# Graph attention kernel: sorted columns in blocks of 64 instead of 128, and the matmuls of a step on four 64x64 tiles of TensorE

## The chip, the cores and the metric

One core of one Trainium2 chip. The metric is the device time of one execution in microseconds. TensorE is called PE, VectorE DVE, ScalarE ACT, GpSimd POOL and SyncE SP, as in the profile.

## The reference

```python
def gnn(X, A, W, a):                       # X 2048x128, A 2048x2048, W 128x128
    XW = X @ W
    s_col, s_row = XW @ a[0, :128], XW @ a[0, 128:]
    Z1 = leaky_relu(s_row[:, None] + s_col[None, :], 0.01)
    den = exp(Z1)
    num = A @ den
    att = where(num != 0, den / where(num != 0, num, 1.0), 0.0)
    return A @ (att @ XW)
h = maximum(layernorm(x), 0.0)
return x + gnn(h, adj, W, a)
```

All tensors are f32. `exp(leaky_relu(s + c))` is the larger of two products, each of a factor of the row and a factor of the column, so where it is known which side is larger, a column of `A @ den` is a weighted sum of columns of A that is shared by many columns ("carries").

## The kernel before, in words

N = 2048 nodes, T = 16 tiles of 128. The columns are sorted by their score c; sorted columns make 16 blocks of 128. A node i needs its den worked out element by element only in the one block in which its threshold -s_i falls; for all other blocks its share is in the carries.

Preparation. SP loads the 16 rows of 128 of adj into a ring of four (`ring`, L252), PE turns each with 16 transposes (`turn_adj`, L390), ACT copies them to `big` (L652), which holds A transposed, in two halves h of 1024 of the index i. SP stores both halves to DRAM (`adj_t`, `store_piece` L262): half 0 after the eighth row, half 1 paced by the loop. DVE compares scores to get the rank of each column (L877 to L893), then the block and the step of each node (L903 to L989), in small operations on 16 tiles x 16 blocks that each wait for the one before. `carries` (L506) multiplies `big` with `carry_w`, 32 columns of weights, in four column tiles of PE; ACT copies the result and stores it behind `adj_t` with four DMAs (`store_carries`, L714). `w_sorted` (the column factor in sorted order) is made by a small matmul, and `node_sorted`, with which POOL gathers the rows of XW in sorted order (`gather_xw`, L343), one gather each second step; ACT scales them (`scale_xw`, L744).

The loop has 64 steps, 32 for each half h. A step holds up to R = 126 nodes of one block, and the last two of the 128 rows are the carries of the block that begins. For step g:

- POOL gathers 128 rows of `adj_t[h]`, 1024 wide, into one of 8 half slots of the ring (`gather`, L348); rows that a step does not use are skipped by their index. It waits until the slots of step g - 8 are done.
- ACT makes `den` (L727), 128x128: one Relu with scale and bias per partition, on the part of `w_bc` that the block number, read from memory at run time, names. It runs five steps ahead.
- PE multiplies them (`slots`, L546): two calls of 512 columns into two PSUM banks, double buffered against `add`.
- DVE adds the 128x1024 result into the block's part of `big` (`add`, L991), each add waiting for the one before.

When a block's last step is done, it is finished in three pieces: ACT takes the reciprocal (`inverse`, L748: Square, Ln, Exp, each on 128x1024, each waiting for the one before), DVE multiplies (`scale` L1003 into a buffer, `att` L1014 back into `big`), and PE adds the product with the block's rows of XW (`product`, L561: 2 calls of 512 columns, K = 128) to the sums in PSUM. `scale_step`, `att_step` and `product_step` (L82 to L89) fix in which step each block has its turn: every second step from step 16 in the first half, and every step from 48 in the second. SP reloads A over each used part, half of a row tile at a time (`reload`, L280), when `att_used` says so.

The order on each engine is written out by hand (L606 to L646 for PE, L776 to L806 for ACT, L1032 to L1057 for DVE). At some steps PE also turns the last two rows (`H1_TURN`), spreads `w_sorted` and the row scores over the partitions (`W_BC_AT`, `ROWS_AT`), and makes the carries of half 1 (`H1_CARRIES`, steps 6 to 13, two tiles a step), which ACT stores at step 14 and then waits for at step 15 (L792).

Tail. The sums of a half are copied (`copy_sums`, L761), turned (`turn_sums`, L575), scaled (`scale_sums`, L1021) and multiplied with A (`final`, L584): for each of 4 column groups c, 8 calls on the sums of half 0 (`final(c, 0)`) and 8 on those of half 1 (`final(c, 1)`), 128x128x512. `final(c, 0)` for c = 2, 3 needs the parts of `big` that the second half still uses, so all of them stand behind the loop, the first four between the last products. Then `turn_product`, an add of x, and the store.

Every f32 matmul call is two PE instructions in the profile.

Of the kernel before, what the change touches and what calls it, by code (L numbers as in the profile page):

```python
# [13 lines left out]
ALU = mybir.AluOpType  # L14
# [7 lines left out]
P = 128  # L22
# [12 lines left out]
def build_gnn(nc, x, adj, w, a, out):  # L35
# [10 lines left out]
    R = P - 2  # L46

    S = (N + R * T) // R
    assert S == 2 * T

# [12 lines left out]
    STEPS = 2 * S  # L63
    BLOCKS = 2 * T

    Q = H // 4
    LAG = 5
    XW_LEAD = 9
# [6 lines left out]
    ROW_EXP_AT = 6  # L75
    H1_CARRIES = {6 + k: (2 * k, 2 * k + 1) for k in range(T // 2)}
    H1_CARRIES_AT = 14

    def last_slot(e):
        return e // T * S + T + e % T  # L80

    def scale_step(e):  # L82
        return 2 * e + T if e < T else S + e

    def att_step(e):
        return scale_step(e) + 2

    def product_step(e):
        return scale_step(e) + LAG  # L89

# [4 lines left out]
    with ExitStack() as ctx:  # L95
# [6 lines left out]
        adj_t = [nc.dram_tensor(f"adj_t{h}", (N + 2 * T, H), F32, kind="Internal").ap() for h in range(2)]  # L102
        adj_t_rows = [v[0:N, :].rearrange("(t p) i -> p t i", p=P) for v in adj_t]
        xw_dram = nc.dram_tensor("xw_dram", (N, FO), F32, kind="Internal").ap()
# [15 lines left out]

        x_sb = reg_w[:, :].rearrange("p (t f) -> p t f", f=P)
        lo_square = reg_w[:, 0:N // 2].bitcast(BF16).rearrange("p (t r) -> p t r", r=P)
        node_in = reg_w[:, CH:CH + T * T].bitcast(BF16).rearrange("p (k t n) -> p k t n", t=T, n=T)
        lo_hot = reg_w[:, N // 2:N].bitcast(BF16).rearrange("p (t r) -> p t r", r=P)
        pick_step = reg_sq[:, 0:3 * T * S].rearrange("p (t n) -> p t n", n=3 * S)
# [5 lines left out]
        squares = [reg_sq[:, k * H:(k + 1) * H] for k in range(2)]  # L131
        scaled = [reg_n[:, k * H:(k + 1) * H] for k in range(2)]
# [3 lines left out]
        def temp(*shape):  # L136
# [5 lines left out]
            assert used[0] <= N  # L142
            v = reg_n[:, at:at + n]
# [8 lines left out]
        iota_step = sb("iota_step", [P, S])  # L152
        iota_tile = sb("iota_tile", [P, T])
        iota_one = sb("iota_one", [P, T])
        node = sb("node", [P, T])
        node_skip = sb("node_skip", [P, T])
        prow = sb("prow", [P, 1])
        row_flag = sb("row_flag", [P, 4])
# [5 lines left out]
        neg_gp = sb("neg_gp", [P, T])  # L164
        w_nat = sb("w_nat", [P, T])
        w_rest = sb("w_rest", [P, T])
        w_split = sb("w_split", [P, WSORT, T], BF16)
        slot_gp = sb("slot_gp", [P, S])
        slot_np = sb("slot_np", [P, S])
        w_sorted = sb("w_sorted", [P, T])  # L170
        w_inv = sb("w_inv", [P, T])
        node_sorted = sb("node_sorted", [P, T], U32)
# [906 lines left out]
```

## Time and profile before

| | us |
|---|---|
| median of 3 runs | 347.01 (346.46 to 350.33) |
| profiled execution, its own time | 346.12 |
| its span, first to last instruction | 344.4 |

PE is busy 316.4 us, DVE 217.3, ACT 193.2, POOL 96.6; the mean granted PE clock is 0.978. A matmul's busy time overlaps that of its neighbours, so the length of a stretch of calls is read from the chain of waits or from start to start, not from the mean of one. A row of the timeline has the start, the length (of the whole run of instructions where it has an x with a number over 1), engine, line, operation, shapes, and in brackets the idle time before it with what ended it. DVE and ACT instructions overlap the next by up to 0.1 us.

### The profile page before, as it was taken

The page shows a single profiled execution, that of the slowest core. Times are in us where ns is not written, and L with a number is a line of the kernel's source. Part 1 is how long each engine was busy: PE and PEld are TensorE (multiplying, and loading weights), DVE is VectorE, ACT ScalarE, POOL GpSimd, SP SyncE. Part 2 cuts the span into 40 slices and gives each one's busy share as a digit, 9 for nine tenths or more (in the row PEclk, how much of TensorE's full clock was granted, in tenths as well). Part 3 has the DMA queues.
Part 4 walks back from the last instruction along what each step waited for, and adds up shares of the span by engine and source line. Part 5 has one row for each costly group of instructions (what it writes and reads, how often), then busy time and mean ns, then how long its engine had stood idle before and what let it go on. Part 6 is the DMA issues. An engine that isn't in the chain of part 4 may idle for free.

```text
span 344.4 us, 4769 instructions
## 1 busy us (share of the span) xinstructions
PE 316.4 (92%) x1532; PEld 168.2 (49%) x1532; DVE 217.3 (63%) x318; ACT 193.2 (56%) x297; POOL 96.6 (28%) x107
## 2 busy tenths in 40 slices
PE   8998987749999997899999999999899699999995
PEld 4998975645663332344444444334333244444442
DVE  5879969811444448899898898999999800000001
ACT  1669977043454217998877873999998700010000
POOL 2001004032675457566544453541000000000000
PEclk9999999886999999999999999999999899999998
DMA  8999999974899971258998733204736211121012
GB/s 273 420 314 386 372 416 417 416 260 173 305 412 415 403 263 32 72 149 298 311 322 269 236 117 132 69 2 155 273 123 220 88 61 61 63 71 50 10 50 61
DMA packets 28333, 73.53 MB, mean 213 GB/s; under 512 B 6547, under 2 KB 13077, under 8 KB 26261
## 3 DMA queue, kind: packets, MB, share of 16 engines
q1 hardware_dynamic: 16132, 53.55, 41.4%
q0 software_dynamic: 9728, 18.37, 15.9%
q10 hardware_dynamic: 2448, 1.31, 1.4%
q8 instruction: 12, 0.20, 0.2%
q14 instruction: 13, 0.10, 0.1%
HBM read 70.32 MB, written 19.14 MB: 260 GB/s over the span
## 4 chain that ended last, share of the span: by engine, by line
PE 77%; DMA 7%; DVE 6%; issue 4%; ACT 3%; ACTq 1%; DVEq 1%; POOLq 0%
PE ps L558 28%; PE ps L591 17%; PE ps L571 14%; PE ps L386 6%; PE ps L511 4%; PE ps L458 3%; DMA ring<-in_adj 2%; DVE big L999 2%; DMA adj_t<-den_now 2%; DMA adj_t<-reg_sq 1%; ACTq L719 1%; DMA ring<-adj_t,slot_idx 1%; PE ps L404 1%; PE ps L451 1%; PE ps L397 1%
## 5 line engine op out<-in xcount | busy, mean ns | idle before, releaser
L558 PE MATMUL ps<-ring,den_now 128*128 128x512 f32 x256 | 122.6, 610 | 10.7 <-DMA ring<-adj_t,slot_idx 5.3
L999 DVE SCALAR_TENSOR_TENSOR big<-big,goes_on,ps 128x1024 f32 x64 | 81.8, 1277 | 43.6 <-PE ps L558 43.3
L359 POOL DMA_INDIRECT ring<-adj_t,slot_idx x64 | 70.9, 1108 | 80.8 <-PE ps L558 51.7
L558 PEld LDWEIGHTS ps<-ring,den_now 128*128 128x128 f32 x256 | 45.6, 192 | 75.0 <-issue 70.5
L591 PE MATMUL ps<-big,row_bc 128*128 128x512 f32 x128 | 58.0, 609 | 5.0 <-issue 3.7
L571 PE MATMUL ps<-big,table 128*128 128x512 f32 x128 | 60.0, 593 | 0.0
L755 ACT ACTIVATE reg_sq<-big 128x1024 f32<-128x1024 f32 x32 | 33.7, 1052 | 16.5 <-DVE big L1018 11.1
L741 ACT ACTIVATE den_now<-reg_w,slot_np,slot_gp 128x128 f32 x64 | 30.7, 484 | 21.0 <-PE ps L558 11.5
L591 PEld LDWEIGHTS ps<-big,row_bc 128*128 128x128 f32 x128 | 24.6, 195 | 35.8 <-issue 34.3
L1010 DVE SCALAR_TENSOR_TENSOR reg_n<-row_bc,w_inv,big 128x1024 f32<-128x1024 f32 x32 | 41.0, 1282 | 1.5
L1018 DVE TENSOR_TENSOR big<-reg_n,reg_sq 128x1024 f32<-128x1024 f32 x32 | 39.0, 1218 | 2.2 <-ACT reg_sq L759 2.2
L656 ACT COPY big<-ps 128x512 f32<-128x512 f32 x64 | 32.5, 624 | 13.8 <-PE ps L386 13.7
L571 PEld LDWEIGHTS ps<-big,table 128*128 128x128 f32 x128 | 24.4, 190 | 30.5 <-issue 30.3
L757 ACT ACTIVATE reg_sq<-reg_sq,eps_col 128x1024 f32<-128x1024 f32 x32 | 36.7, 1148 | 1.0
L759 ACT ACTIVATE reg_sq<-reg_sq 128x1024 f32<-128x1024 f32 x32 | 33.8, 1057 | 1.0
L386 PE MATMUL ps<-ident,ring 128*128 128x128 f32 x256 | 31.8, 279 | 2.4 <-ACT big L656 1.3
L386 PEld LDWEIGHTS ps<-ident,ring 128*128 128x128 f32 x256 | 28.9, 144 | 4.6 <-issue 3.1
L1025 DVE TENSOR_TENSOR row_bc<-ps,p_nat 128x1024 f32<-128x1024 f32 x2 | 2.4, 1220 | 33.6 <-PE ps L580 33.6
L1056 DVE TENSOR_TENSOR ring<-ps,ring 128x512 f32<-128x512 f32 x4 | 2.8, 692 | 28.0 <-PE ps L602 28.0
L765 ACT COPY ring<-ps 128x512 f32<-128x512 f32 x2 | 1.2, 585 | 33.0 <-PE ps L571 33.0
L344 POOL DMA_INDIRECT table<-xw_dram,node_sorted x16 | 18.0, 1122 | 4.9 <-issue 2.7
L806 ACT COPY ring<-ps 128x512 f32<-128x512 f32 x4 | 2.3, 585 | 28.9 <-PE ps L591 28.9
(177 smaller groups left out, 210.8 us busy)
## 6 DMA issues: line engine op xcount, KB each, us to landing
ring<-in_adj SPq DMA_DIRECT2D x16, 1024.0 KB, 7.9
adj_t<-big SPq DMA_DIRECT2D x16, 1024.0 KB, 16.9
big<-adj_t SPq DMA_DIRECT2D x32, 512.0 KB, 4.0
reg_w<-in_x SPq DMA_DIRECT2D x2, 512.0 KB, 4.5
xw_dram<-table ACTq DMA_DIRECT2D x1, 1024.0 KB, 8.2
ring<-adj_t,slot_idx POOLq DMA_INDIRECT x64, 5.5
out<-ring SPq DMA_DIRECT2D x4, 256.0 KB, 2.3
table<-xw_dram,node_sorted POOLq DMA_INDIRECT x16, 4.8
```

The source lines that it names most:

```text
L359: nc.gpsimd.indirect_dma_start(out=half_slots[k], out_offset=None, in_=adj_t[h], in_offset=bass.IndirectOffsetOnAxis(ap=slot_idx[:, s:s + ...
L386: last = nc.tensor.transpose(ps[:, C + g, k * P:(k + 1) * P], ring[:, r % RING, t * P:(t + 1) * P], ident[:])
L558: nc.tensor.matmul(ps[:, b + c, :], den_now[:, k, :], half_slots[k][:, c * CH:(c + 1) * CH], start=True, stop=True).then_inc(num_done, 1)
L571: nc.tensor.matmul(ps[:, C + h * HC + c, :], table[:, J, 0:FO], half_of(h, J, c * CH, CH), start=(J == 0), stop=(J == T - 1), skip_group_c ...
L591: last = nc.tensor.matmul(ps[:, c, :], att_sum[:, t, :], half_of(c // HC, t, c % HC * CH, CH), start=(t == 0), stop=(t == T - 1))
L656: nc.scalar.copy(big[:, g * G:(g + 1) * G, r * P:(r + 1) * P], ps[:, C + g, :].rearrange("p (k i) -> p k i", k=G)).then_inc(adj_sb, 1)
L755: nc.scalar.activation(sq, half_of(h, J), ACT.Square).then_inc(squared, 1)
L757: nc.scalar.activation(sq, sq, ACT.Ln, bias=eps_col[:, 1:2]).then_inc(logged, 1)
L759: nc.scalar.activation(sq, sq, ACT.Exp, scale=-1.0).then_inc(recip_ok, 1)
L999: V.scalar_tensor_tensor(out=part, in0=part, scalar=goes_on[:, s:s + 1], in1=ps[:, b:b + HC, :].rearrange("p b n -> p (b n)"), op0=ALU.mul ...
L1010: V.scalar_tensor_tensor(out=scaled[e % 2], in0=row_bc[:, h * H:(h + 1) * H], scalar=w_inv[:, J:J + 1], in1=half_of(h, J), op0=ALU.max, op ...
L1018: V.tensor_tensor(half_of(h, J), scaled[e % 2], squares[e % 2], ALU.mult).then_inc(att_ok, 1)
```

## The change

Blocks are 64 columns wide (B), so there are NB = 32 of them. A step is a pair of half-steps of 62 nodes and two carry rows each: rows 0 to 63 of a slot belong to one half-step and rows 64 to 127 to the next. A half has HS = 65 half-steps in PAIRS = 33 steps, so the loop has 66 steps. The result of a half-step is 64 columns x 1024, and it lies as 128 partitions x 512: the two 512-wide halves of i are the two column tiles.

```diff
-    R = P - 2
-    S = (N + R * T) // R
+    B = P // 2
+    NB = N // B
+    R = B - 2
+    HS = NB + N // R
+    PAIRS = (HS + 1) // 2
-    STEPS = 2 * S
-    BLOCKS = 2 * T
+    STEPS = 2 * PAIRS
+    BLOCKS = 2 * NB
-    H1_TURN = {0: T - 2, 1: T - 1}
+    H1_TURN = {0: T - 1}
-    ROWS_AT = {4: ((0, 7), (1, 4)), 5: ((2, 5), (3, 7))}
-    H1_CARRIES = {6 + k: (2 * k, 2 * k + 1) for k in range(T // 2)}
-    H1_CARRIES_AT = 14
+    ROWS_AT = {4: (0, 7), 5: (1, 4)}
+    H1_CARRIES = {12 + k: (k,) for k in range(T)}
+    H1_CARRIES_AT = 28
+    SCATTERED_EARLY = 12
+    FINAL_FROM = 55
+    FINAL_UNITS = 2
+    PARTIAL_AT = {FINAL_FROM + (c + 1) * T // 2 // FINAL_UNITS: c for c in range(HC)}
+    def last_half(e):
+        return e // NB * HS + min(e % NB + HS - NB, HS - 1)
+    def inverse_at(e):
+        if e < NB:
+            return PAIRS // 2 + 1 + e
+        return PAIRS + max((e % NB + HS - NB) // 2, PAIRS // 2)
+    def scale_at(e):
+        return inverse_at(e) + 1
+    def product_at(e):
+        return inverse_at(e) + 3
```

SP loads XW in sorted order twice over (for partitions 0 to 63 and 64 to 127), in three parts, the first after four pieces of half 1 are stored, and reloads A by whole rows:

```diff
+            def load_xw(k, first, n):
+                for q in range(2):
+                    sp.dma_start(xw_parts[k][q * B:(q + 1) * B, :, :],
+                                 xw_sorted[first * B:(first + n) * B, :].rearrange("(b j) f -> j b f", j=B)
+                                 ).then_inc(xw_loaded[k], 16)
-                sp.dma_start(half_of(h, t), adj_t[h][t * P:(t + 1) * P, :]).then_inc(reloaded[h][t], 16)
+            def reload(h, k):
+                t = h * (T // 2) + k // 2
+                sp.dma_start(half_of(h, k), adj_t[k % 2][t * P:(t + 1) * P, :]).then_inc(reloaded[h][k], 16)
```

POOL scatters XW by rank, two tiles ahead of `sort_in`, ten behind it and four behind `gather(3)`; `gather_xw` and `node_in` are gone:

```diff
+            def scatter(t):
+                nc.gpsimd.indirect_dma_start(
+                    out=xw_sorted, out_offset=bass.IndirectOffsetOnAxis(ap=rank_int[:, t:t + 1], axis=0),
+                    in_=table[:, t, 0:FO], in_offset=None).then_inc(xw_scattered, 16)
```

PE:

```diff
-                    for q in range(4):
-                        last = nc.tensor.matmul(ps[q * 2 * T:(q + 1) * 2 * T, bank, 0:Q], carry_w[:, t, :],
-                                                half_of(h, t, q * Q, Q),
+                    for q in range(2):
+                        last = nc.tensor.matmul(ps[q * B:(q + 1) * B, bank, :], carry_w[:, t, :],
+                                                half_of(h, t, q * CH, CH),
...
+            turn_adj(T - 2)
...
-                for c in range(HC):
-                    nc.tensor.matmul(ps[:, b + c, :], den_now[:, k, :], half_slots[k][:, c * CH:(c + 1) * CH],
-                                     start=True, stop=True).then_inc(num_done, 1)
+                for r in rows_of(g):
+                    own = slice(r * B, (r + 1) * B)
+                    for c in range(HC):
+                        last = nc.tensor.matmul(ps[c * B:(c + 1) * B, b + r, :], den_now[own, k, 0:B],
+                                                half_slots[k][own, c * CH:(c + 1) * CH], start=True, stop=True)
+                    last.then_inc(num_done, 1)
```

(`turn_adj(T - 2)` stands ahead of the loop.) `product(e)` now runs once for each of 64 blocks, and the finals are units of one call:

```diff
-                    nc.tensor.matmul(ps[:, C + h * HC + c, :], table[:, J, 0:FO],
-                                     half_of(h, J, c * CH, CH),
+                    own = slice(c * B, (c + 1) * B)
+                    nc.tensor.matmul(ps[:, C + h * HC + c, :], xw_of(b)[own, :], part_of(h, b)[own, :],
...
+            def final_first(c, t):
+                pe.wait_ge(reloaded[0][2 * t + c // HC], 16)
+                last = nc.tensor.matmul(ps[:, C + c % HC, :], att_sum[0][:, t, :], adj_t_at(t, c),
+                                        start=(t == 0), stop=(c < HC and t == T // 2 - 1), skip_group_check=True)
+            def final_last(c):
...
+                for _ in range(FINAL_UNITS if g >= FINAL_FROM else 0):
+                    final_first(*units[f])
+                    f += 1
```

ACT:

```diff
+                if r == T - 4:
+                    for t in range(T):
+                        nc.scalar.mul(table[:, t, 0:FO], table[:, t, 0:FO], w_nat[:, t:t + 1]).then_inc(xw_scaled, 1)
...
+                for r in rows_of(g):
+                    own = slice(r * B, (r + 1) * B)
+                    b = nc.scalar.value_load(block_int[r * B:r * B + 1, m:m + 1], min_val=0, max_val=NB - 1)
+                    nc.scalar.activation(den_now[own, k, 0:B], w_bc[own, bass.ds(b * B, B)], ACT.Relu,
+                                         bias=slot_np[own, m:m + 1], scale=slot_gp[own, m:m + 1]).then_inc(den_ok, 1)
-                if e >= 2:
-                    act.wait_ge(att_ok, e - 1)
+                if e >= 4:
+                    act.wait_ge(att_ok, e - 3)
```

DVE, the order in a step:

```diff
+                for r in range(2):
+                    if r < len(now):
+                        scale(now[r])
+                    if r in rows_of(g):
+                        add(g, r)
+                    if r < len(now):
+                        att(now[r])
```

`inverse`, `scale` and `att` work on 128x512 parts; `scale` writes in place, and there are four buffers for the squares. The small DVE operations between the rank and the slots work on 16 tiles x 32 blocks (`wide` on 33 x 32), with some more of them for pairs, and the XW rows are scaled by ACT ahead of the scatter rather than behind the gather. In the tail, the first parts of the product for c = 0, 1 are kept in SBUF (`partial`, copied by ACT in steps 59 and 63) and added by DVE; those for c = 2, 3 stay in PSUM.

## Rows read from the trace of the kernel before

**Rows 1.** Page, part 1: busy us, share of the span, instructions.

```profile
PE 316.4 (92%) x1532; PEld 168.2 (49%) x1532; DVE 217.3 (63%) x318; ACT 193.2 (56%) x297; POOL 96.6 (28%) x107
```

**Rows 2.** Windows: busy time and count by engine, PEclk, DMA share, GB/s.

```profile
100.00:105.00 5.00, 5.00 (x33) 1.77 (x36) 1.46 (x2) 3.36 (x4) 3.90 (x4) 1.00 1.03 415
240.00:260.00 20.00, 18.73 (x43) 7.58 (x42) 19.38 (x17) 18.27 (x21) 0.00 (x0) 1.00 0.53 189
```

**Rows 3.** Groups: busy us, mean ns of one, idle before.

```profile
L558 PE MATMUL ps<-ring,den_now 128*128 128x512 f32 x256 | 122.6, 610 | 10.7 <-DMA ring<-adj_t,slot_idx 5.3 <-DVE big L999 5.1
```

**Rows 4.** Timeline of DVE in the loop's second half; two adds.

```profile
219.19 1.27 DVE L999 SCALAR_TENSOR_TENSOR big<-big,goes_on,ps 128x1024 f32 x1
220.38 1.22 DVE L1018 TENSOR_TENSOR big<-reg_n,reg_sq 128x1024 f32<-128x1024 f32 x1
221.71 1.28 DVE L1010 SCALAR_TENSOR_TENSOR reg_n<-row_bc,w_inv,big 128x1024 f32<-128x1024 f32 x1
222.91 1.28 DVE L999 SCALAR_TENSOR_TENSOR big<-big,goes_on,ps 128x1024 f32 x1
...
131.34 2.70 DVE L999 SCALAR_TENSOR_TENSOR big<-big,goes_on,ps 128x1024 f32 x2
```

**Rows 5.** Timeline of ACT in the loop's second half; three dens.

```profile
218.08 1.04 ACT L755 ACTIVATE reg_sq<-big 128x1024 f32<-128x1024 f32 x1
219.16 1.15 ACT L757 ACTIVATE reg_sq<-reg_sq,eps_col 128x1024 f32<-128x1024 f32 x1
220.34 1.06 ACT L759 ACTIVATE reg_sq<-reg_sq 128x1024 f32<-128x1024 f32 x1
221.30 0.48 ACT L741 ACTIVATE den_now<-reg_w,slot_np,slot_gp 128x128 f32 x1
221.69 1.06 ACT L755 ACTIVATE reg_sq<-big 128x1024 f32<-128x1024 f32 x1
...
72.96 1.77 ACT L741 ACTIVATE den_now<-reg_w,slot_np,slot_gp 128x128 f32 x3 [0.17 <-issue]
```

**Rows 6.** Groups by form: 512-wide instructions.

```profile
L694 ACT COPY row_bc<-ps 128x512 f32<-128x512 f32 x4 | 2.3, 586 | 1.0 <-PE ps L458 0.9
...
L957 DVE TENSOR_TENSOR den_now<-reg_n,iota_step 128x512 f32<-128x512 f32 x1 | 0.7, 686 | 0.0
```

**Rows 7.** Tiled warm-up's weight loads (timeline); the chain of waits.

```profile
4.42 2.67 PEld L404 LDWEIGHTS ps<-den_now 64*64 64x64 f32 x48 [0.18 <-issue]
...
101.69 1.00 PE ps L511 x16
102.69 1.91 PE ps L558 x4
```

**Rows 8.** Preparation: timeline, chain of waits, DMA issues.

```profile
55.01 7.11 PE L511 MATMUL ps<-big,reg_n 128*32 128x256 f32 x128
...
62.59 4.64 ACTq L719 DMA_DIRECT2D adj_t<-den_now  x4
...
73.27 1.26 POOL L359 DMA_INDIRECT ring<-adj_t,slot_idx  x1 [12.29 <-DMA adj_t<-den_now]
...
78.01 3.75 PE ps L558 x4
...
adj_t<-den_now ACTq DMA_DIRECT2D x4, 32.0 KB, 6.9
adj_t<-reg_sq ACTq DMA_DIRECT2D x4, 32.0 KB, 3.4
```

**Rows 9.** DVE's last att (timeline); chain of waits, tail.

```profile
274.57 1.22 DVE L1018 TENSOR_TENSOR big<-reg_n,reg_sq 128x1024 f32<-128x1024 f32 x1 [1.00 <-ACT reg_sq L759]
...
304.56 3.45 PE ps L571 x8
...
308.67 0.67 PE ps L580 x4
...
310.65 14.00 PE ps L591 x32
```

More of the change, by code:

```diff
@@ L141, in temp, with early @@
             used[0] += n
[L142 to L143 removed]
+            assert used[0] <= 3 * N // 4
+            v = row_bc[:, at:at + n]
+            if len(shape) == 2:
+                v = v.rearrange("p (a b) -> p a b", b=shape[1])
+            return v
+        early_used = [3 * N // 4]
+        def early(*shape):
+            n = 1
+            for d in shape:
+                n *= d
+            at = early_used[0]
+            early_used[0] += n
+            assert early_used[0] <= N
+            v = row_bc[:, at:at + n]
             if len(shape) == 2:
@@ L491, in _ @@
             pe.wait_ge(bound_in_ok, 1)
-            nc.tensor.matmul(ps[:, 1, 0:T], ones[:], bound_in, start=True, stop=True).then_inc(bound_done, 1)
+            nc.tensor.matmul(ps[:, 1, 0:NB], ones[:], bound_in, start=True, stop=True).then_inc(bound_done, 1)
             pe.wait_ge(shorts_ok, 2)
@@ L974, in _ @@
+            dve.wait_ge(sorted_done, 1)
+            link(V.tensor_reduce(w_sorted[:], ps[:, 1, 0:WSORT * NB].rearrange("p (k n) -> p n k", n=NB), AX_X, ALU.add))
+            pairs = w_sorted[:, :].rearrange("p (t k) -> p t k", k=2)
+            for k in range(2):
+                V.tensor_copy(w_pair[k * B:(k + 1) * B, :], pairs[k * B:(k + 1) * B, :, k]).then_inc(w_pair_ok, 1)
+            link(V.tensor_tensor(wide, by_block(first_step, PAIRS), by_tile(iota_half[:], NB), ALU.is_equal))
             link(V.tensor_reduce(begins[:], wide, AX_X, ALU.add))
@@ new lines, in _ @@
+            link(V.tensor_scalar(half, block_of[:], 0.5, -0.25, ALU.mult, ALU.add))
+            link(V.tensor_scalar(half, half, MAGIC, None, ALU.add))
+            link(V.tensor_scalar(half, half, MAGIC, None, ALU.subtract))
+            link(V.scalar_tensor_tensor(out=half, in0=half, scalar=float(N // CH - 2), in1=block_of[:], op0=ALU.mult,
+                                        op1=ALU.add))
+            link(V.tensor_scalar(block_at[:], half, float(CH), None, ALU.mult))
+            for k in range(2):
+                if k:
+                    link(V.tensor_scalar(first_step, first_step, float(PAIRS), None, ALU.subtract))
+                link(V.tensor_tensor(wide_on, by_block(first_step, PAIRS), by_tile(iota_pair[:], NB), ALU.is_equal))
+                part = goes_on[:, k * PAIRS:(k + 1) * PAIRS]
+                link(V.tensor_reduce(part, wide_on, AX_X, ALU.add))
+                V.tensor_scalar(part, part, -1.0, 1.0, ALU.mult, ALU.add).then_inc(goes_on_ok, 1)
@@ new lines, in _, with add @@
+            V.reciprocal(w_inv[:], w_sorted[:]).then_inc(w_inv_ok, 1)
+            def add(g, r):
+                h, m = g // PAIRS, g % PAIRS
+                i = halves(g) + r
+                bank = g % 2 * HC + r
+                at = V.value_load(block_at[r * B:r * B + 1, m:m + 1], min_val=0, max_val=(T - 1) * N + CH)
+                if i:
+                    dve.wait_ge(num_added, i)
+                dve.wait_ge(num_done, i + 1)
+                part = big_flat[:, bass.ds(at + h * H, CH)]
+                V.scalar_tensor_tensor(out=part, in0=part, scalar=goes_on[:, 2 * m + r:2 * m + r + 1],
+                                       in1=ps[:, bank, :], op0=ALU.mult, op1=ALU.add).then_inc(num_added, 1)
```

581 lines of the change are left out of this document (292 added, 289 removed).

## The prediction, made before the changed kernel was run

> **What bounds the kernel now.** I read the page's busy shares first [rows 1]: PE 92%, DVE 63%, ACT 56%, so the kernel looks bound by PE. The share is an average over stages, so the table by stage came next [rows 2]: in 240 to 260 us DVE is busy 19.38 of 20 us and ACT 18.27, PE 18.73, so the second part of the loop already hangs on all three. The group of the slots' matmuls [rows 3] says what PE waited for: of 10.7 us in front of the slots, 5.3 for one gather and 5.1 for DVE. Then I took one step of the second half from the timeline, DVE and ACT apart [rows 4, 5], and the chain of waits for the start and the tail of the kernel [rows 8, 9]. The kernel has three parts: up to the first slots at 78.0 us; a loop of 64 steps; and, from DVE's last att of the loop (274.57 + 1.22 = 275.8 [rows 9]), a tail of 69 us in which almost only PE works (finals, 14.00 us for 32 instructions, and the last products) to the end at 344.4.
>
> **The two kinds of time.** On PE one f32 instruction of 512 columns takes 0.43 us in a stream (3.45 us for 8, 14.00 for 32 [rows 9]) and each matmul call is two, so 0.86. On DVE, start to start, a step of the second half is add 1.19, att 1.33, scale 1.20, 3.72 together [rows 4]. On ACT it is Square 1.08, Ln 1.18, Exp 0.96, den 0.39, 3.61 [rows 5]. So PE (1.72 slots, 1.72 product = 3.44) is not what the second half's steps last: halving the slots' PE time cannot shorten them.
>
> **The change, part by part.**
> Slots. 64 steps of 2 calls (1.72) become 66 steps of four 64x64 tiles. That such tiles run together is shown by the tiled warm-up at the start [rows 7]: 48 weight loads, one for each 64x64x256 instruction, in 2.67 us, so four per 0.22 us, where one instruction of 256 columns alone would take 0.215. With 512 columns I take 0.455 for four, so 0.91 a step. The bounds are 0.86 and 3.44 (no overlap); the row is next to the lower.
> The Trainium skill, "TensorE: Matmul & The Clock Gate", Part 3, gives 3.07 times for four row tiles; by that a step would be 1.12 and the late sum 2 us longer. The row above shows 3.9 times, and with a margin I stay by it.
> Change of tile shape. Slots (64x64), product (64x128) and final (128x128) now follow one another. In the loop of before, slots after carries take 1.91 and eight carry calls 1.00 [rows 7], where 1.72 and 0.86 would be the pure streams: 0.33 for two changes of shape, 0.165 each.
> The Trainium skill, "TensorEngine Tiling (Array Packing)", Key Properties, says that changing the tiling mode drains the array. The 0.33 agrees. If changes were free, the sum would be 340.4 and not 347.0.
> Product. Two calls of 128 rows become, for each of 64 blocks, two calls of 64 rows in different halves of the array. If the pair runs together it is 0.87 a block, 56 us in all as before. If not, 1.72 (a rival).
> DVE. 130 adds, 64 scales, 64 atts of 512 columns. A 512-wide tensor-tensor takes 0.686 [rows 6], against 1.22 for 1024, so a half-wide instruction saves 0.53 and not 0.62: add 0.66, scale 0.67, att 0.80, and a second add 0.66 to 0.75. One step with one block is 2.8, with two blocks 4.25. Two adds in a row wait for one another: two of 1024 took 2.70 where one takes 1.28, so 1.42 apart [rows 4]; 512 wide gives 0.89. Reading the block number from memory ahead of each add is taken as hidden beneath the instruction before it, as it is now (an add starts 1.20 behind a scale of 1.28).
> ACT. Square, Ln, Exp of 512: the copy of 512 takes 0.586 [rows 6], so start to start I take 0.62, 0.71, 0.55. Bounds are half of the 1024's (0.54, 0.59, 0.48) and 0.68, 0.78, 0.64. The dens double, 64 to 130, and a quarter of the elements does not make them cheaper: three dens in a row took 1.77 with 0.49 for the last, 0.64 apart [rows 5], the block number's load between them. Behind an Exp of 0.6 the first is no longer covered either. So Exp to den 0.64, den to den 0.64, den to Square 0.36.
> One-block step: 0.64 + 0.64 + 0.36 + 0.62 + 0.71 = 2.97. Two-block step: 2.97 + 0.55 + 0.62 + 0.71 = 4.85. ACT, not DVE, now sets the steps: this takes the place of PE.
>
> **The sum, in the profiled execution's time.**
> Start. The carries begin at 55.0, when their weights are ready, and take 7.11 [rows 8]. Blocks double, so eight DVE operations on 16 x 16 arrays grow to 16 x 32: seven at about 0.27 (512 x 1.04 ns less 256 x 1.04), a strided reduce 0.45, the two weights 0.83 more each, the rank's copy 0.2: 4.4 later, 59.4. The carries' 64-wide columns run two at a time, not four: 16 x 2 x 0.43 = 13.8 (with the transition to 73.2). Copy 0.6; two DMAs issued at 1.16 each (4.64 for four), the last landing 3.4 to 6.9 after its issue, by the carries of either half [rows 8]; I take 4.5, nearer to the second half's: 79.5. Gather 0.9 later, first data 4.7 after that (73.27 to 78.01): slots begin at 85.2 against 78.0. The node index chain (twice as wide, four more small steps) is ready near 77.5 and hides behind it, as do the last but one row's turning and 12 of the scatters; on POOL 16 scatters replace 16 gathers of XW of the same size. If the carries were no longer, that chain alone would still cost about 5.
> First stage, steps 0 to 16. The first slots run at the lower clock (3.75 for what takes 1.72 later [rows 8]), then row 15 is turned: slots 1 at 89.6. POOL issues four gathers and four scatters at 1.3 before gather 4 (one took 1.26 [rows 8]): 90.9, landing near 97, 3 us later than the slots would take it. Then 8 steps at 1.8 (two adds) and 5 at 1.95 (0.91 slots, 0.87 carries, 0.17 a change): 123.
> Middle, inverses 0 to 31, one a step: 32 x 2.97 + 1.9 for the carries' copy and two DMA issues = 97, to 220.1; the DVE work behind it 1.5: 221.6.
> Late. Inverse 32: 1.9; four two-block steps 19.4; copying the sums 1.2; DVE behind it 2.0: 246.1, when the first final can start. From here PE has 10 slots (9.1), 25 products (21.8), 32 half-finals calls (27.5) and 40 changes of shape (6.6): 65.0, a little above ACT's pace. So 311.3 at the turning of the last sums.
> Tail. From that point before (308.67) to the end, 35.7 [rows 9]; the same work follows: 347.0. The half of the finals that moved into the loop (27.5 of PE) is the gain that pays for all this: the tail behind DVE's last att, 69 before, is about 42.
> 347.0 + 1.7 around the span = 348.7 beside the profiled 346.1; the median of the runs is 0.9 above that one, so I forecast 349.5: no change that counts, with a lean to slower.
>
> **Rivals.**
> (a) ACT is not the bound, faster. If narrow ACT instructions cost in proportion (0.54, 0.59, 0.48), a step is 2.7 and DVE's 2.75 decides: 7 less in the middle, 2 late, 2 more at the start from the lower landing time: 338.5. For it: no row shows Square, Ln or Exp at 512, only a copy. Against it: the 0.64 between dens, which no width changes, and ACT's 18.27 of 20 in 240 to 260 with the wide ones [rows 2].
> (b) DMA in the first stage, slower. At 100 to 105 us the queues carry 415 GB/s at share 1.03 [rows 2] with steps of 2.9 us. With steps of 1.8 the gathers (264 KB each) and the second half's stores (1 MB per two steps) ask for 435. If gathers and not stores are held back, 17 steps at 2.3 give 8.5 more: 358. It decides as soon as a gather takes over 10 us from issue to landing. Against it: stores can lag to step 25 with nobody waiting, and PE waited for one gather only, the first, in the slots' row [rows 3].
> (c) The product's pairs run one behind the other. The middle stays near 3, but 25 products after 246 cost 0.86 each more: 371. The tiled warm-up has pairs over rows too, hence 0.05.
>
> **Numbers.** Measurement tells 1% from no change, 3.5 us. Forecast case 0.43 (own range 343 to 356), (a) 0.35, (b) 0.17, (c) 0.05. Of the forecast case 0.24 lies within 1% of 347, 0.18 above it and 0.01 below. Faster 0.36, same 0.24, slower 0.40. The range, 333 to 360, takes (a) with DVE's bound a little lower and (b), and leaves (c) out.
>
> **What the profile of the changed kernel would show.** Slots begin near 85; the carries at the start take near 13.8; the first Square at 512 columns stands near 123; between 130 and 215 ACT is busy over 95% and PE under 80%; dens are 0.64 apart; DVE adds near 0.75 each; the slots' four tiles take 0.91 a step; late PE is full; the last turn_sums near 311. I am wrong if ACT idles in the middle (then (a)), if slots wait for gathers in 90 to 120 (then (b)), or if a product takes 1.7 (then (c)).

## The result: 384.2 us, slower by a tenth, where 349.5 was forecast

| | before | after |
|---|---|---|
| median of the runs | 346.84 us | 384.22 us (383.25 to 384.58) |
| span of the profiled execution | 344.4 | 381.5 |
| ratio, 95% interval | | 1.105 (1.097 to 1.112) |

The forecast, its range (333 to 360) and its first sign were wrong. The page of the changed kernel, parts 1 and 4:

```profile
PE 308.8 (81%) x1764; PEld 131.5 (34%) x1764; DVE 259.2 (68%) x471; ACT 242.2 (63%) x458; POOL 96.1 (25%) x109
...
PE 50%; ACT 21%; DVE 9%; issue 8%; DVEq 5%; ACTq 4%; DMA 2%
```

PE's busy time fell a little against [rows 1], and yet it is no longer what the kernel hangs on: only half of the chain that ended last is PE's (77% before). 9% of it stands on DVEq and ACTq, the queues of the two engines, where nothing counts as busy; before it was 2%. A share of the chain is not yet what its removal gains; the experiments below measure that.

The landmarks of the two sums, side by side (us, profiled execution; the steps are the prediction's):

| step of the sum | forecast | measured |
|---|---|---|
| the carries at the start begin, last | 59.4, 13.8 | 60.3, 13.9 |
| first slots | 85.2 | 88.0 |
| first Square | 123 | 138.9 |
| one middle step | 2.97 | 3.52 |
| first final | 246.1 | 280.5 |
| from there to the last sums' turning | 65.0 | 65.3 |
| from there to the end | 35.7 | 35.7 |

The steps up to the slots' first gather came within 1 us, and those behind the first final within 0.3. The 34 us came in between: 2.8 ahead of the first slots, 13.1 in the first stage, 18.5 in the middle. The first Square, and the first and the last finals of the loop (timeline of ACT, chain of waits):

```profile
138.87 0.63 ACT L838 ACTIVATE reg_sq<-big 128x512 f32<-128x512 f32 x1 [3.86 <-DVE big L1101]
```

```profile
280.54 1.91 PE ps L666 x4
...
340.47 5.35 PE ps L666 x12
```

The timeline of ACT in a middle step shows where (start, length, engine, line, operation, and in brackets the idle time before it):

```profile
180.03 0.63 ACT L842 ACTIVATE reg_sq<-reg_sq 128x512 f32<-128x512 f32 x1
180.84 0.44 ACT L828 ACTIVATE den_now<-reg_w,slot_np,slot_gp 64x64 f32 x1 [0.18 <-issue]
181.68 0.43 ACT L828 ACTIVATE den_now<-reg_w,slot_np,slot_gp 64x64 f32 x1 [0.40 <-issue]
182.14 0.63 ACT L838 ACTIVATE reg_sq<-big 128x512 f32<-128x512 f32 x1
182.80 0.72 ACT L840 ACTIVATE reg_sq<-reg_sq,eps_col 128x512 f32<-128x512 f32 x1
183.56 0.63 ACT L842 ACTIVATE reg_sq<-reg_sq 128x512 f32<-128x512 f32 x1
```

Exp to den is 0.81 (0.64 forecast), den to den 0.84 (0.64), den to Square 0.46 (0.36). "Issue" ahead of both dens says that the engine waited for no other engine. What stood ahead of it is the read of the block number. Its instructions are not counted as busy, so they have no row in the groups; asked for by line, from 150 to 250 us, they are (duration in ns: least/median/most; L1095 and L827 are the reads of after, L993 and L740 those of before):

```profile
L1095 DVEq TENSOR_LOAD <-block_at x56: 322/523/544, 150.2 to 249.8; - x56
L827 ACTq TENSOR_LOAD <-block_int x55: 288/452/482, 150.9 to 247.8; - x55
```

```profile
L993 DVEq TENSOR_LOAD <-block_int x34: 298/304/316, 150.0 to 248.9; - x34
L740 ACTq TENSOR_LOAD <-block_int x33: 271/276/287, 151.2 to 246.8; - x33
```

Each read takes 0.52 and 0.45 us where it took 0.30 and 0.28 before, and there are 130 on each engine and not 64. In the first stage (DVE's timeline and the reads at 95 to 118 us, of after):

```profile
98.09 0.75 DVE L1101 SCALAR_TENSOR_TENSOR big<-big,goes_on,ps 128x512 f32 x1 [1.42 <-issue]
100.40 0.75 DVE L1101 SCALAR_TENSOR_TENSOR big<-big,goes_on,ps 128x512 f32 x1 [1.56 <-PE ps L619]
102.66 0.75 DVE L1101 SCALAR_TENSOR_TENSOR big<-big,goes_on,ps 128x512 f32 x1 [1.51 <-issue]
...
122.20 0.75 DVE L1101 SCALAR_TENSOR_TENSOR big<-big,goes_on,ps 128x512 f32 x1 [0.29 <-DVE big L1101]
123.24 0.75 DVE L1101 SCALAR_TENSOR_TENSOR big<-big,goes_on,ps 128x512 f32 x1 [0.29 <-DVE big L1101]
```

```profile
L1095 DVEq TENSOR_LOAD <-block_at x13: 515/1729/1864, 94.7 to 117.9; - x13
```

Two adds are 2.3 us apart around 100 us and 1.03 around 122. Followed instruction by instruction, the chain of waits between two adds of after is all queue:

```profile
95.92 0.75 DVE big L1101
96.67 0.93 DVEq L1095
97.60 0.04 issue
97.63 0.19 DVEq L1095
...
98.00 0.05 DVEq L1101
98.04 0.05 issue
98.09 0.75 DVE big L1101
```

The load starts with the add before it (its part beyond the add's end is the 0.93) and is followed by 0.5 us of register work, an assertion and waits (97.60 to 98.09). So an add can follow another after load + 0.51: 0.52 + 0.51 = 1.03, as measured when the queues are quiet; 1.73 + 0.51 = 2.24 with traffic, against 2.3. On ACT it is load + 0.38: 0.45 + 0.38 = 0.83. The kernel before paid the same 0.30 + 0.51 = 0.81, beneath an instruction of 1.2. The slow loads of the first stage were there as well (1.0 to 1.6), beneath steps of 2.9 us that were PE's.

PE's clock changed as well. Waiting for the adds, PE was granted a clock of 0.50, the lower of its two levels, from 106 to 124 us, where the kernel before had 1.00. Slots took 2.05 us there and not 1.0. It is a consequence more than a cause: of the chain from 94 to 126 us only 3.2 us are slots, the rest is DVE, its queue and "issue". From 126.2 us to the first Square the chain is PE's alone, at full clock: six pairs of slots and carries, 2.1 us each where 1.95 was forecast.

### The profile page after: what moved, and what is told of

It reads as the page before. It is cut to its first block, busy times and chain, and to the rows that moved or that the text cites. A ratio compares the mean times of both kernels' runs of the same rounds, so it can differ in the third digit from the quotient of the medians.

```text
span 381.5 us, 6230 instructions
## 1 busy us (share of the span) xinstructions
PE 308.8 (81%) x1764; PEld 131.5 (34%) x1764; DVE 259.2 (68%) x471; ACT 242.2 (63%) x458; POOL 96.1 (25%) x109
## 4 chain that ended last, share of the span: by engine, by line
PE 50%; ACT 21%; DVE 9%; issue 8%; DVEq 5%; ACTq 4%; DMA 2%
PE ps L666 8%; PE ps L619 8%; PE ps L637 8%; PE ps L677 7%; ACT reg_sq L840 6%; ACT reg_sq L838 6%; PE ps L576 6%; DVE big L1101 5%; PE ps L451 5%; ACT den_now L828 4%; DVEq L1095 4%; ACT reg_sq L842 3%; ACTq L827 3%; DMA ring<-in_adj 2%; PE ps L469 1%
## 5 line engine op out<-in xcount | busy, mean ns | idle before, releaser
L1101 DVE SCALAR_TENSOR_TENSOR big<-big,goes_on,ps 128x512 f32 x130 | 97.1, 747 | 43.8 <-PE ps L619 20.3
L619 PE MATMUL ps<-ring,den_now 64*64 64x512 f32 x520 | 80.6, 683 | 53.7 <-DVE big L1101 46.2
L828 ACT ACTIVATE den_now<-reg_w,slot_np,slot_gp 64x64 f32 x130 | 56.8, 437 | 49.6 <-issue 46.9
L1111 DVE SCALAR_TENSOR_TENSOR big<-row_bc,w_inv,big 128x512 f32<-128x512 f32 x64 | 48.0, 750 | 20.6 <-ACT reg_sq L838 20.4
L619 PEld LDWEIGHTS ps<-ring,den_now 64*64 64x64 f32 x520 | 16.2, 142 | 108.9 <-ACT den_now L828 75.3
L840 ACT ACTIVATE reg_sq<-reg_sq,eps_col 128x512 f32<-128x512 f32 x64 | 46.2, 722 | 2.1
L1118 DVE TENSOR_TENSOR big<-big,reg_sq 128x512 f32<-128x512 f32 x64 | 44.2, 691 | 0.9 <-ACT reg_sq L842 0.9
L838 ACT ACTIVATE reg_sq<-big 128x512 f32<-128x512 f32 x64 | 40.0, 624 | 6.5 <-DVE big L1101 4.3
L842 ACT ACTIVATE reg_sq<-reg_sq 128x512 f32<-128x512 f32 x64 | 40.3, 630 | 2.0
L637 PE MATMUL ps<-big,table 64*128 64x512 f32 x128 | 37.7, 687 | 0.0
L637 PE MATMUL ps<-big,reg_n 64*128 64x512 f32 x128 | 34.7, 632 | 0.0
## 6 DMA issues: line engine op xcount, KB each, us to landing
adj_t<-big SPq DMA_DIRECT2D x16, 1024.0 KB, 13.1
```

The source lines that it names most:

```text
L619: last = nc.tensor.matmul(ps[c * B:(c + 1) * B, b + r, :], den_now[own, k, 0:B], half_slots[k][own, c * CH:(c + 1) * CH], start=True, stop ...
L637: nc.tensor.matmul(ps[:, C + h * HC + c, :], xw_of(b)[own, :], part_of(h, b)[own, :], start=(b == 0), stop=(b == NB - 1), skip_group_check ...
L828: nc.scalar.activation(den_now[own, k, 0:B], w_bc[own, bass.ds(b * B, B)], ACT.Relu, bias=slot_np[own, m:m + 1], scale=slot_gp[own, m:m + ...
L838: nc.scalar.activation(sq, part_of(h, b), ACT.Square).then_inc(squared, 1)
L840: nc.scalar.activation(sq, sq, ACT.Ln, bias=eps_col[:, 1:2]).then_inc(logged, 1)
L842: nc.scalar.activation(sq, sq, ACT.Exp, scale=-1.0).then_inc(recip_ok, 1)
```

## The experiments

Each kernel was compared with the kernel before on the same chip. Two rivals of the theory that the reads cost the time were A, that the narrow instructions themselves or their number cost the time, and B, the prediction's rival (b), the gathers.

**1. The reads left out**, on both engines, on ACT alone, on DVE alone (the block number is then fixed and does not follow the data):

```diff
-                    b = nc.scalar.value_load(block_int[r * B:r * B + 1, m:m + 1], min_val=0, max_val=NB - 1)
+                    b = min((2 * m + r) // 2, NB - 1)
...
-                at = V.value_load(block_at[r * B:r * B + 1, m:m + 1], min_val=0, max_val=(T - 1) * N + CH)
+                at = (lambda b: b // 2 * N + b % 2 * CH)(min((2 * m + r) // 2, NB - 1))
```

> The changed kernel with fixed block numbers in place of the reads from memory, on ACT and DVE: half-step i of a half uses block min(i // 2, 31); left out: that the block follows the data. My theory (the reads are what the prediction missed): the dens at the start 8 x 0.38 less, 3 us; the first stage 13 less (adds 0.89 apart, not 1.03 to 2.3); the middle 2.97 a step and not 3.52, 18 less. Sum 34 less, so 350 +- 5 us, the first Square near 123 to 127. Rival A (narrow instructions and twice as many of them cost their own time, the read is hidden): under 5 less, 379 or more. Rival B (the gathers are held back by the stores in the first stage): only the middle falls, 366, and the first Square stays behind 135.

> As before, but fixed block numbers on ACT alone. My theory: the start 3 less; the first stage still held by DVE's reads (two adds 4.5 a step at 96 to 114 us), 0 to 2 less; the middle 3.52 to between 2.97 and 3.2, where DVE with its reads may become the bound: 10 to 18 less. 366 us, between 361 and 371. Rival A: 380 or more.

> As before, but fixed block numbers on DVE alone. My theory: in the first stage ACT's reads (1.6 each at full DMA, with their register work 2.0, so 4.0 for the two of a step) take DVE's place nearly at once: 2 to 5 less; the middle is ACT's and stays at 3.52. 380 us, between 377 and 383. If only DVE's reads held the first stage, 371. Rival A: 384.

Measured: 350.4 us without any (1.013 of before, 1.008 to 1.019), 358.1 without ACT's (1.033, 1.029 to 1.038), 382.4 without DVE's (1.106, 1.100 to 1.112). So 34 of the 37 us are the reads (32 of 36 by the ratios), and rival A falls: 130 dens and adds of the same widths, without reads, cost 34 less, though each lasts as long with its read as without (a den 437 and 431 ns, an add 747 and 744). The parts don't add up, since the engines take each other's place. ACT alone gives 26, more than expected: first Square to first final fell from 141.6 us to 119.7, the whole way to what no reads give (120.3), where I had let DVE hold it at up to 3.2 a step. DVE alone gives 2 at most (nothing by the ratios, 1.106 and 1.105), the two together 34; in the first stage either engine's reads hold it (first Square at 136.2 and 134.4, and at 127.5 without any). In the middle, ACT without reads:

```profile
181.61 0.63 ACT L842 ACTIVATE reg_sq<-reg_sq 128x512 f32<-128x512 f32 x1
182.14 0.88 ACT L828 ACTIVATE den_now<-reg_w,slot_np,slot_gp 64x64 f32<-64x64 f32 x2
183.05 0.63 ACT L838 ACTIVATE reg_sq<-big 128x512 f32<-128x512 f32 x1
183.72 0.72 ACT L840 ACTIVATE reg_sq<-reg_sq,eps_col 128x512 f32<-128x512 f32 x1
184.47 0.63 ACT L842 ACTIVATE reg_sq<-reg_sq 128x512 f32<-128x512 f32 x1
```

The step is 2.86. Exp to den is 0.53 and the second den follows 0.45 behind the first.

**2. Why a read takes 0.52.** All reads from partition 0, `block_int[0:1, m:m + 1]` and `block_at[0:1, m:m + 1]` (the second half-step then works with the first's block):

> The changed kernel with every read from partition 0, where it alternates between partitions 0 and 64 (left out: the second half-step's own block, it takes the first's). If the switch of partition is why a quiet read takes 0.52 on DVE and 0.45 on ACT and not the 0.30 and 0.28 of before: reads fall to 0.30 and 0.28, a den 0.17 earlier each, 0.35 a middle step, 11 us there, 2 to 4 in the first stage, about 370 us. If the switch is not the reason: reads stay at 0.52 and 0.45 and the time at 384.

Measured: 368.0 us (1.064, 1.059 to 1.070), first Square at 133.0. The loads from 150 to 250 us:

```profile
L1095 DVEq TENSOR_LOAD <-block_at x59: 298/307/344, 150.7 to 248.5; - x59
L827 ACTq TENSOR_LOAD <-block_int x59: 271/278/300, 151.3 to 249.8; - x59
```

The alternation between partitions 0 and 64 was the reason. 16 of the 37 us are its (14 by the ratios). The changed kernel itself has a place that agrees: in the middle of the loop the last step of half 0 has one half-step only, so the next read comes from partition 0 a second time, and that one load takes 0.32 on DVE (at 193.5 us) and 0.29 on ACT, the least values of the two rows from 150 to 250 us above.

**3. The kernel before with each read doubled**, the extra one unused: once also from partition 0, once from partition 64.

```diff
+                _ = V.value_load(block_int[64:65, s:s + 1], min_val=0, max_val=T - 1)
                 J = V.value_load(block_int[0:1, s:s + 1], min_val=0, max_val=T - 1)
```

> The kernel before with every block number read twice on ACT and on DVE (the first value unused), all from partition 0. My theory: the second read is hidden wherever an instruction of 1.2 us stands ahead of it (quiet reads 0.30 and 0.28, with the register work 0.5 each), and shows only at 90 to 120 us, where two reads of 1.0 to 1.6 take 3.0 to 3.7 and a step 2.9: 2 to 8 more, 351 us, between 347 and 355. If 64 more reads cost what the change's 66 more seem to cost (34 us by the runs without them): over 370. If nothing shows: 346.

> The kernel before with the second, unused read taken from partition 64, so that the partition switches at every read, as in the changed kernel (both reads from partition 0: 352.4). My theory: quiet reads rise from 0.30 and 0.28 to 0.52 and 0.45 here too; two of them with their register work take 1.5 on DVE and 1.3 on ACT, more than the 1.2 to 1.3 of the instruction ahead, so the steps of the second half, 3.72 on DVE, grow by 0.2 to 0.3: 6 to 9 more than with both from partition 0, 360, between 356 and 364. If it is not the switch but something of the changed kernel's tables: reads stay at 0.30 and the time at 352.

Measured: 352.4 us with both from partition 0 (1.014, 1.008 to 1.020), 366.3 with the alternation (1.054, 1.050 to 1.059). The number of reads is the same. Loads and DVE's timeline with the alternation:

```profile
L994 DVEq TENSOR_LOAD <-block_int x16: 518/525/533, 202.7 to 255.8; - x16
L995 DVEq TENSOR_LOAD <-block_int x17: 514/520/527, 199.7 to 256.7; - x17
```

```profile
238.13 1.28 DVE L1012 SCALAR_TENSOR_TENSOR reg_n<-row_bc,w_inv,big 128x1024 f32<-128x1024 f32 x1
240.04 1.28 DVE L1001 SCALAR_TENSOR_TENSOR big<-big,goes_on,ps 128x1024 f32 x1 [0.62 <-issue]
```

An add begins 1.91 behind a scale and not 1.20 [rows 4], though the scale lasts 1.28: two loads of 0.52 and their register work no longer fit beneath it. With 0.30 each, the add is 1.45 behind the scale. The difference of 0.46, over 32 steps, is the 14 us between the two kernels; I had put it at 0.2 to 0.3, hence 366 and not 360. The switch costs in the kernel before too; that the reads were cheap before was cover and one partition.

**4. Traffic.** Seven of half 1's eight stores fourteen steps later, with the first two parts of XW loaded behind the first store and the third behind the last:

```diff
-                    sp.wait_ge(num_done, halves(2 * k))
+                    sp.wait_ge(num_done, halves(2 * k + STORES_LATER))
```

`STORES_LATER` is 14 and counts steps; the expectations, here and below, call them half-steps by mistake.

> The changed kernel with seven of the eight 1 MB stores of half 1 fourteen half-steps' count (seven steps' pairs) later, so that they run beside the middle and not beside the first stage; all reads stay. My theory: with the queues quiet the reads of steps 3 to 16 fall from 1.0 to 1.8 us back to 0.52 and 0.45, two adds take 2.06 a step and not up to 4.5, the first Square comes at 128 to 131 and not 138.9, and the middle loses little of it again: 376, between 372 and 380. If the reads are slow for another reason than the traffic: 384. If it is the gathers that the traffic holds back: also 376, but with reads still above 1 us.

Measured: 377.4 us (1.088, 1.081 to 1.094), the first Square at 130.5. The loads on DVE at 95 to 118 us:

```profile
L1097 DVEq TENSOR_LOAD <-block_at x21: 514/522/1546, 94.2 to 117.5; - x21
```

21 adds in the time of 13, and a median load of 0.52 and not 1.73: with the stores gone, the loads are quick again. It is not the rate alone. In the changed kernel the queues carry 405 GB/s at 96 to 114 us, while `big` is stored, but 415 at 190 to 200 us as well, while A is reloaded and rows are gathered, and there the loads are quick (the window's row as in [rows 2], then the loads):

```profile
190.00:200.00 10.00, 7.92 (x36) 1.67 (x35) 7.53 (x11) 8.03 (x15) 4.50 (x5) 0.83 1.03 415
L1095 DVEq TENSOR_LOAD <-block_at x5: 322/526/531, 190.0 to 198.4; - x5
```

And in this run, where the delayed stores are issued at 124.7 to 162.6 us, the slow loads moved with them, at 228 GB/s only (124 to 144 us):

```profile
L1097 DVEq TENSOR_LOAD <-block_at x14: 515/620/1105, 123.7 to 143.1; - x14
```

So the slow loads go with the stores from `big` to DRAM. Why is open, and not every store does it: in the changed kernel three more, issued at 127 to 130 us, left them at 0.63 or less. Of the 8.4 us gained at the first Square, 2.8 were lost again in the middle (144.4 from there to the first final, for 141.6).

The same with fixed block numbers, and the copy of the second chunk of `w_bc` moved ahead of the dens:

> Fixed block numbers on both engines (350.4 alone), with the same two edits: the copy ahead of the dens and half 1's stores later. It asks what the traffic costs when no read is there to be slowed. Prediction's rival (b) (gathers held back by the stores): the first Square, 127.5 without reads where 123 was forecast, falls to 122 to 124, and the time to 345, between 342 and 348. If the gathers are not held back: 349 to 351. If the late stores disturb the middle instead: above 352.

Measured: 348.4 us (1.001, 0.997 to 1.005), first Square at 126.8 against 127.5. This is between my numbers and settles little: stores are not what holds the first stage when the reads are gone. What does is mostly one gather. Without reads (350.4), PE and POOL:

```profile
92.16 1.16 PE L523 MATMUL ps<-ident,w_pair 128*128 128x128 f32 x8
100.36 1.13 PE L619 MATMUL ps<-ring,den_now 64*64 64x512 f32 x4 [7.04 <-issue]
```

```profile
89.42 0.96 POOL L399 DMA_INDIRECT xw_sorted<-table,rank_int  x1 [0.31 <-issue]
90.68 1.04 POOL L426 DMA_INDIRECT ring<-adj_t,slot_idx  x1 [0.30 <-issue]
```

Slots 4 wait 7 us for gather 4, which stands behind four scatters. The trace calls the wait "issue" and names no DMA, but the gather, issued at 90.68, landed 9.6 us later, at 100.3, and its slots begin at 100.36; with late stores it landed at 99.6, and they begin at 99.67. No run moved the scatters. Its landing was forecast for 97, 3 us earlier. In the changed kernel it landed at 96.9, as forecast, and slots 4 began at 98.98, behind an add.

**5. Cheaper reads, none left out.** First one read of two registers a step; then everything together, with eight registers for four steps; then two registers with the other two edits. In all three the row of partition 64 is moved to partition 0 by a small DMA:

```diff
-                    b = nc.scalar.value_load(block_int[r * B:r * B + 1, m:m + 1], min_val=0, max_val=NB - 1)
+                    load_all(nc.scalar, int_both[0:1, :, m:m + n], NB - 1, int_regs)
```

> The changed kernel with both block numbers of a step read by one instruction into two registers, from partition 0, on ACT and on DVE; the row of partition 64 comes to partition 0 by one small DMA for each table; no range assertion. If a read costs by the instruction: 0.30 and 0.28 for each pair, the second den 0.45 behind the first, the middle 2.9 a step as without reads, one read of 1.2 to 1.7 a step in the first stage: 355, between 351 and 361. If it costs by the register: two times 0.3, as with every read from partition 0: 366, between 362 and 370. Rival A (the read is hidden, the switch of partition was all): 368.

> All at once: one read of eight registers for four steps, from partition 0; the second chunk of the column factor copied ahead of the dens; half 1's stores fourteen half-steps later. My theory adds up: start 2.8 less, the reads 33 less, the gathers and reads of the first stage undisturbed, 6 less: 342, between 337 and 349. If a read costs by the register, 0.3 each: 360.

> One read of two registers a step (as in the run with one read a step, 360.3), and with it the two other edits of the run with everything: the second chunk of the column factor copied ahead of the dens, half 1's stores fourteen half-steps later. The run with everything missed its 342 (363.8) with first Square at 127.9, as hoped for, but a middle of 130 us; the reads of eight registers took 1.2 us there even when the queues were quiet, up to 3.4 when not, and hold both engines at once. My theory: with two registers the first Square stays near 127 and the middle falls to the 124 of one read a step: 351, between 346 and 356. If the late stores and not the long reads cost the middle: 358 or more.

Measured: 360.3 us (1.037, 1.029 to 1.045), 363.8 (1.051, 1.044 to 1.057) and 358.5 (1.033, 1.028 to 1.038). I missed the second by 22 us and the third by 7. The quiet loads, of two registers and of eight:

```profile
L91 DVEq TENSOR_LOAD <-at_both x11: 504/511/523, 200.2 to 229.7; - x11
```

```profile
L92 DVEq TENSOR_LOAD <-at_both x3: 1256/1264/1268, 202.4 to 226.9; - x3
```

On DVE 0.30 for one register, 0.51 for two, 1.26 for eight: the second costs 0.21, each of the next six 0.13. The Trainium skill, "Runtime: NRT & Kernel Launch", section "Instruction fetch mechanics", puts a TENSOR_LOAD, there one of the program's preamble, at some 200 ns for each register even in bulk. The second register agrees, the further ones here are cheaper (0.75 for six on DVE). The Trainium skill, "DMA: Bandwidth & Descriptors", section "Latency and other measured facts", gives a floor of about 600 ns for a `tensor_load`. The quiet single loads of both kernels here, 0.28 to 0.52, lie below it, and the measurement decides. In the load itself a pair (0.51) is hardly cheaper than two reads from one partition (0.60); the rest is the register work and the assertion. Eight at once are cheaper in sum but come in one piece that no instruction covers, and under traffic one took 3.4 us (ACT, at 93.5 us). With two registers the middle, from first Square to first final, fell from 129.7 to 126.9 only, where one read a step with early stores had 124.0. So both explanations that the expectation set against each other hold a part: the long reads 2.8, and the late stores 2.9, the same as in the run with them alone.

**6. The same 130 reads, covered.** Single registers, all from partition 0 (the row of partition 64 moved there by a small DMA for each table), assertions kept, and ACT's second den of a step behind Square; the second chunk copied early.

```diff
                 nc.scalar.activation(sq, part_of(h, b), ACT.Square).then_inc(squared, 1)
+                if between is not None:
+                    den(between, (1,))
```

> The changed kernel with all 130 reads of one register each on ACT and on DVE and their assertions, but all from partition 0 (the row of partition 64 moved there by two small DMAs), the second den of a step behind Square instead of behind the first den, and the second chunk copied ahead of the dens. My theory: a read costs only what the instruction ahead of it does not cover: 0.28 + 0.37 of register work fits beneath Exp and beneath Square, a middle step is 0.65 + 0.40 + 0.65 + 0.40 + 0.76 = 2.86, as with no reads at all, 2.97 to 3.0 where DVE decides; the first stage keeps its slow reads (133 for the first Square, 2 earlier by the copy). 131 + 122 to the first final at 253, 356 us, between 351 and 361. If the number of reads counts and not their cover: no better than every read from partition 0, 368.

Measured: 358.1 us (1.032, 1.027 to 1.037), first Square at 132.2, first final at 253.4. That is 26 less than the changed kernel with as many reads, and 10 less than with all reads from partition 0 uncovered (368.0); nearly all of that is in the middle, 121.3 us from first Square to first final for 131.6. The middle step, on ACT:

```profile
195.75 0.43 ACT L834 ACTIVATE den_now<-reg_w,slot_np,slot_gp 64x64 f32 x1
196.21 0.72 ACT L848 ACTIVATE reg_sq<-reg_sq,eps_col 128x512 f32<-128x512 f32 x1
196.96 0.63 ACT L850 ACTIVATE reg_sq<-reg_sq 128x512 f32<-128x512 f32 x1
197.60 0.44 ACT L834 ACTIVATE den_now<-reg_w,slot_np,slot_gp 64x64 f32 x1
197.94 0.61 ACT L844 ACTIVATE reg_sq<-big 128x512 f32<-128x512 f32 x1
198.59 0.43 ACT L834 ACTIVATE den_now<-reg_w,slot_np,slot_gp 64x64 f32 x1
```

No idle time stands ahead of either den, and the step is 2.84, as with no reads. The time is level with the best of the kernels that leave nothing out, and still slower than the kernel before. Against the run without reads 5.6 us of span remain, 4.7 of them in the first stage, under traffic, and 1.0 in the middle.

**7. The finals behind the loop**, as the prediction's largest gain:

```diff
-                for _ in range(FINAL_UNITS if g >= FINAL_FROM else 0):
+                for _ in range(0):
```

> The changed kernel with the 32 calls of the first finals all behind the last product, and the two copies of partial sums behind the sums' copy. The prediction has them as a gain of 27.5 us of PE, worth it only where the loop's end is not PE's. Theory: in the changed kernel ACT's two-block step lasts 5.44 from 300 to 311 us and PE's 4.85, so the finals lie in PE's shadow nearly whole: the last product ends near 337 as now and 27.5 of finals follow it where 3 stand now: the time rises by 17 to 22, to 401 to 406. If PE was the bound of the late steps and ACT only kept up, the loop ends earlier without them and half comes back: 392 or less.

Measured: 399.5 us (1.150, 1.146 to 1.154). The chain of waits of this kernel:

```profile
333.22 1.13 PE ps L637 x4
334.35 27.66 PE ps L666 x64
362.01 0.89 PE ps L654 x8
364.20 14.00 PE ps L677 x32
```

The finals in the loop are worth 15.3 us, not 27.5. They take 27.7 us of PE behind the last product; but that product ends at 334.35 and not at 340.47, 6.1 earlier, and in the changed kernel 5.35 us of finals stood behind it already: 27.7 - 6.1 - 5.4 = 16.2, the difference of the spans. The rise is 2 us below the expected range. In both kernels ACT's two-block steps last 5.45 and stand at the same times up to 310 us, within 0.6; the 6.1 us that the finals add to the loop come behind that.

## Why the prediction was wrong, by its own steps

- **Tile shapes, products, tail: right.** In the late chain slots take 1.02 (0.91 + 0.17 forecast), two products 1.92 (1.74 + 0.17), two finals 1.91 (1.72 + 0.17); the stretch with finals 65.3 (65.0), the tail 35.7 (35.7). Rival (c) is out. By the Trainium skill's 3.07 times for four row tiles ("TensorE: Matmul & The Clock Gate", Part 3) slots with a change of shape would have taken, as an estimate, 1.12 + 0.17 = 1.29; the trace has 1.02 and decides for the 3.9 times of [rows 7].
- **Start: within 1 us up to the gather, 2.8 late at the slots.** Carries 0.9 late, first gather issued at 79.95 for 80.4. But slots 0 waited 5.8 us for ACT's copy L814 of the second chunk, which stood behind eight dens 0.83 apart. The step counted gather and data and left ACT's queue out. With the copy ahead of them, slots began at 84.3 (section 6).
- **Failed step: "Reading the block number from memory ahead of each add is taken as hidden beneath the instruction before it, as it is now."** The instruction before it was to shrink from 1.28 to 0.75, and I did not ask how long the read takes. Its rows were there to be asked for by line: 0.30 + 0.51 = 0.81, over 0.75 even at the old price, and 1.0 to 1.6 + 0.51 in the very stage where I put adds 0.89 apart. From first slots to first Square 37.8 us were forecast, 50.9 measured, and 43.3 in the kernel without reads. So the reads are 7.6 of the 13.1 us in that comparison; most of the other 5.5 is there gather 4, 4.4 up to its slots. The terms that the sum lists for this stage also add up to 121.2 (97 + 8 x 1.8 + 5 x 1.95) and not to 123; it does not say what the rest is.
- **Failed step: the dens' 0.64.** It was read from three dens of before, where ACT's load from one partition is 0.28: 0.28 + 0.38 = 0.66 agrees. It is mis-sized because the load became 0.45 when the partition alternates: 0.83. 32 steps of 0.55 more are 17.6 of the 18.5 us of the middle. 0.37 of the 0.55 are the two dens; the rest is in gaps without a read in them, each mis-sized a little (den to Square 0.46 for 0.36, Square to Ln 0.66 for 0.62, Ln to Exp 0.76 for 0.71). With the reads out the dens come at 0.53 and 0.45 for 0.64, and the step is 2.86 for 2.97.
- **Rival (a), "ACT is not the bound, faster", 0.35:** its steps of 2.7 never came; ACT's gaps alone, without reads, are 2.86.
- **Rival (b), 0.17:** slower, but by another mechanism. The stores did hold back the first stage, by slowing the reads and not the gathers. Its condition, a gather of over 10 us from issue to landing, was met in the kernel before already: 19 gathers issued from 76 to 120 us took 5.5 to 14.9, 13.0 in the median, and PE waited for none of them.
- **Its signs.** "ACT is busy over 95% between 130 and 215" failed: it was busy 63.7 of 85 us, PE 67.5 (columns as in [rows 2]):

```profile
130.00:215.00 85.00, 67.53 (x350) 15.61 (x348) 66.55 (x95) 63.74 (x113) 29.55 (x27) 0.96 0.56 201
```

  And yet ACT and its queue made up the whole chain from 180 to 200 us, since the queue's time is not busy time. By the prediction's own words an idle ACT in the middle meant rival (a), the faster one. I had listed no sign that would have pointed at the queue.

Without the reads the changed kernel runs at 350.4, where the forecast was 349.5. This says that the other terms were sized about right in sum, not that each was: the first Square comes 4.5 us late in it (127.5 for 123), which ACT's shorter steps (2.86 for 2.97) make up in part. That the sum comes so near is partly luck.

## What to carry to other kernels

Before halving instructions, list what the queue does between them (loads into registers, register work, assertions, waits) and compare that sum with the new length, not the old: here 0.81 us beneath 1.2 was free, and 1.03 beneath 0.75 set the pace. It must be asked for by line, since neither busy shares nor the groups show it; "issue" ahead of a small instruction is its trace. Take run-time values from one partition, cover each read with a wide instruction, and keep the reads out of stretches in which large tiles are stored to DRAM.

## What was not expected of the hardware

- A one-register load from memory takes 0.30 us on DVE and 0.28 on ACT from the same partition as the one before, 0.52 and 0.45 where partitions 0 and 64 alternate; in both kernels. The one load of the changed kernel's middle without a switch took 0.32 and 0.29.
- While 1 MB pieces of `big` are stored to DRAM, most of the same loads take 1.0 to 1.9 us in both kernels (changed kernel: 405 GB/s at 96 to 114 us), and one of eight registers up to 3.4. Beside reloads and gathers at 415 GB/s they stay at 0.52 and 0.45.
- Further registers in one load cost 0.12 to 0.21 us each when it is quiet (two 0.51 and 0.48, eight 1.26 and 1.18, on DVE and ACT).
